# Pre-activation binary convolution on 8 cores: images and result laid out in DRAM transfer by transfer

### What is the reference?

```python
def _L0_conv_ref(x, weight, bias0):
    ma = x + bias0
    ba = jnp.sign(ma)
    scaling = jnp.mean(jnp.abs(weight), axis=(1, 2, 3), keepdims=True)
    bw = jnp.sign(weight) * scaling
    return jax.lax.conv_general_dilated(ba, bw, window_strides=(1, 1), padding=((1, 1), (1, 1)),
                                        dimension_numbers=('NCHW', 'OIHW', 'NCHW'))

def _gn(v, G=32, eps=1e-05):
    B_, C_, H_, W_ = v.shape
    g = v.reshape(B_, G, C_ // G, H_, W_)
    m = jnp.mean(g, axis=(2, 3, 4), keepdims=True)
    s = jnp.var(g, axis=(2, 3, 4), keepdims=True)
    return ((g - m) / jnp.sqrt(s + eps)).reshape(v.shape)

x = x + _L0_conv_ref(_gn(x), weight, bias0)      # x: (32, 128, 56, 56), weight: (128, 128, 3, 3)
```

### What was edited?

The host hands each core its images as one flat array in which each load's [128, s] block is contiguous, in the order of the loads, and takes the result back as one flat array with each store's block contiguous, in the order of the stores. In the kernel only the DRAM side of the transfers differs: a load or a store now covers one contiguous block, where it covered 128 rows that lay 12,544 bytes apart. The SBUF side, the number, order and size of the transfers, and their waits stay. The transfer of weights and bias stays too.

```diff
+def store_at(n):
+    return C * W * sum(end - first for _, _, first, end in STORES[:n])
+
+def by_load(images):
+    import numpy as _np
+    return _np.concatenate([_np.ravel(_np.reshape(images[i], (C, PIX))[:, first * STAT:end * STAT])
+                            for i in range(IMAGES) for first, end in LOADS[i]])
...
-    x_v = x.rearrange("n c h w -> n c (h w)")
-    out_v = out.rearrange("n c h w -> n c (h w)")
+    def block_of(flat, at, size):
+        return flat[at:at + C * size].rearrange("(c s) -> c s", c=C)
...
                 sp.dma_start(image_rows(i, first * 8, end * 8).rearrange("c h w -> c (h w)"),
-                             x_v[i, :, first * STAT:end * STAT]).then_inc(x_loaded[i][q], 16)
+                             block_of(x, C * (i * PIX + first * STAT), (end - first) * STAT)).then_inc(x_loaded[i][q], 16)
...
-                sp.dma_start(out_v[i, :, first * W:end * W],
+                sp.dma_start(block_of(out, store_at(n), (end - first) * W),
                              image_rows(i, first, end).rearrange("c h w -> c (h w)")).then_inc(stored, 16)
...
-    x = nc.dram_tensor("x", (IMAGES, C, H, W), F32, kind="ExternalInput").ap()
+    x = nc.dram_tensor("x", (IMAGES * C * PIX,), F32, kind="ExternalInput").ap()
...
-    out = nc.dram_tensor("out", (IMAGES, C, H, W), F32, kind="ExternalOutput").ap()
+    out = nc.dram_tensor("out", (IMAGES * C * PIX,), F32, kind="ExternalOutput").ap()
```

More of the change, by code:

```diff
@@ L68, with from_stores @@
 WARM_UP = (14, 8)
+def store_at(n):
[4 more added lines that the diff above has]
+                            for i in range(IMAGES) for first, end in LOADS[i]])
+def from_stores(flat):
+    import numpy as _np
+    images = _np.empty((IMAGES, C, H, W), flat.dtype)
+    for n, (i, bottom, first, end) in enumerate(STORES):
+        rows = flat[store_at(n):store_at(n) + C * W * (end - first)]
+        images[i, :, bottom * HALF + first:bottom * HALF + end] = _np.reshape(rows, (C, end - first, W))
+    return images
 def preact_binary_conv(nc, x, weight, out):
-    x_v = x.rearrange("n c h w -> n c (h w)")
-    out_v = out.rearrange("n c h w -> n c (h w)")
+    def block_of(flat, at, size):
+        return flat[at:at + C * size].rearrange("(c s) -> c s", c=C)
     ctx = ExitStack()
@@ L215, in load, with store @@
                 sp.dma_start(image_rows(i, first * 8, end * 8).rearrange("c h w -> c (h w)"),
-                             x_v[i, :, first * STAT:end * STAT]).then_inc(x_loaded[i][q], 16)
[L218 to L221, removed]
+                             block_of(x, C * (i * PIX + first * STAT), (end - first) * STAT)).then_inc(x_loaded[i][q], 16)
+            def store(n):
+                i, bottom, first, end = STORES[n]
+                for m in range(len(PIECES)):
+                    if any(j == i and a < end and first < b for c in range(*PIECES[m]) for j, a, b in rows_of(c)):
+                        sp.wait_ge((top_out, bottom_out)[bottom][m], 1)
                 first, end = first + bottom * HALF, end + bottom * HALF
-                sp.dma_start(out_v[i, :, first * W:end * W],
+                sp.dma_start(block_of(out, store_at(n), (end - first) * W),
                              image_rows(i, first, end).rearrange("c h w -> c (h w)")).then_inc(stored, 16)
@@ L230, in _ @@
                         sp.dma_start(w_and_bias[:, :], weight).then_inc(w_loaded, 16)
-            for half_rows in STORES:
-                store(*half_rows)
+            for n in range(len(STORES)):
+                store(n)
             sp.wait_ge(stored, len(STORES) * 16)
@@ L644 @@
     by_channel = _np.concatenate([by_channel, bias_column, unused], axis=1)
-    maps = [{"x": images[k * IMAGES:(k + 1) * IMAGES], "weight": by_channel} for k in range(CORES)]
+    maps = [{"x": by_load(images[k * IMAGES:(k + 1) * IMAGES]), "weight": by_channel} for k in range(CORES)]
     r = _run(nc, maps, core_ids=list(range(CORES)))
-    return _np.concatenate([r.results[k]["out"] for k in range(CORES)], axis=0)
+    return _np.concatenate([from_stores(r.results[k]["out"]) for k in range(CORES)], axis=0)
```

### Where does the old version spend its time?

The page is one execution under the profiler, slowest core; times in us unless marked ns, Lnnn a source line. Parts: engine busy times, 40 slices in busy tenths (PEclk is TensorE's granted clock), DMA queues, the critical chain, the costliest instruction groups (busy, mean ns, idle before and its releaser), DMA issues.

```text
span 55.5 us, 681 instructions; the slowest of 8 cores (54.1 to 55.5 us)
## 1 busy us (share of the span) xinstructions
PE 39.8 (72%) x211; PEld 33.4 (60%) x211; DVE 42.3 (76%) x82; ACT 33.1 (60%) x46; POOL 14.4 (26%) x37
## 2 busy tenths in 40 slices
PE   0006998059279929996979999999999999990000
PEld 0007997059168729865948779688887787760000
DVE  0247267655999897999999996999998798999200
ACT  4600000034999960999999979979599897190000
POOL 5896000003004987000353000495000530000000
PEclk9999999999999999999999999999999999999655
DMA  0699799999999999993200404038999969999980
GB/s 0 145 305 250 190 242 278 310 322 297 290 340 289 346 314 358 338 337 119 76 13 4 161 0 163 3 120 334 400 380 329 389 226 378 367 358 331 353 251 0
DMA packets 6482, 13.47 MB, mean 243 GB/s; under 512 B 720, under 2 KB 4304, under 8 KB 6480
## 3 DMA queue, kind: packets, MB, share of 16 engines
q1 hardware_dynamic: 6480, 13.45, 75.1%
HBM read 7.02 MB, written 6.42 MB: 242 GB/s over the span
## 4 chain that ended last, share of the span: by engine, by line
PE 39%; DVE 17%; DMA 14%; POOL 9%; ACT 7%; SPq 3%; issue 3%; DVEq 1%
PE psum L593 33%; DMA image<-x 14%; DVE chunk_stats L408 7%; POOL w_abs L282 7%; PE psum L571 4%; DVE packed L446 3%; SPq L215 3%; POOL std L273 2%; ACT w_abs L316 2%; DVE image L451 2%; ACT sign L320 2%; ACT sign L335 2%; ACT taps L311 1%; DVE channel L415 1%; PE psum L559 1%
## 5 line engine op out<-in xcount | busy, mean ns | idle before, releaser
L593 PE MATMUL psum<-packed,taps 128*128 128x448 f32 (+1 forms) x135 | 30.4, 373 | 3.0 <-DVE packed L446 2.6
L593 PEld LDWEIGHTS psum<-packed,taps 128*128 128x128 f32 x135 | 23.8, 189 | 6.7 <-DVE packed L446 3.7
L408 DVE BATCH_NORM_STATS2 chunk_stats<-image 128x6 f32<-128x448 f32 x28 | 15.8, 613 | 3.5 <-DMA image<-x 3.5
L548 PE MATMUL psum<-same_group 128*128 128x128 f32 x44 | 6.8, 322 | 4.6 <-DMA image<-x 4.6
L548 PEld LDWEIGHTS psum<-same_group 128*128 128x128 f32 x44 | 6.5, 235 | 4.6 <-POOL same_group L261 4.6
L446 DVE SCALAR_TENSOR_TENSOR packed<-sign 128x896 fp32r<-128x896 f16 (+3 forms) x10 | 8.8, 878 | 0.3
L339 ACT ACTIVATE rounded<-psum 128x448 f32<-128x448 f32 (+2 forms) x12 | 7.2, 600 | 2.8 <-PE psum L593 2.7
L451 DVE SCALAR_TENSOR_TENSOR image<-psum,scale,image 128x448 f32<-128x448 f32 (+2 forms) x11 | 8.4, 777 | 0.6 <-PE psum L571 0.5
L335 ACT ACTIVATE sign<-image,offset 128x1568 f16<-128x1568 f32 (+1 forms) x6 | 8.3, 1402 | 0.0
L320 ACT ACTIVATE sign<-image,offset 128x392 f16<-128x392 f32 (+3 forms) x8 | 5.7, 755 | 3.2 <-DVE offset L434 3.2
L311 ACT ACTIVATE taps<-w_and_bias 128x384 fp32r<-128x384 f32 x3 | 1.5, 513 | 9.8 <-DMA w_and_bias<-weight 9.8
(11 more groups left out here) (35 smaller groups left out, 16.6 us busy)
## 6 DMA issues: line engine op xcount, KB each, us to landing
image<-x SPq DMA_DIRECT2D x11, 448.0 KB, 12.1
out<-image SPq DMA_DIRECT2D x16, 224.0 KB, 3.4
image<-x SPq DMA_DIRECT2D x6, 224.0 KB, 9.6
out<-image SPq DMA_DIRECT2D x3, 448.0 KB, 3.1
out<-image SPq DMA_DIRECT2D x6, 112.0 KB, 3.2
out<-image SPq DMA_DIRECT2D x2, 336.0 KB, 3.1
w_and_bias<-weight SPq DMA_DIRECT2D x1, 584.0 KB, 8.9
```

Source lines behind the costliest of these rows:

```text
L408: ins = nc.vector.bn_stats(chunk_stats[i][:, c, :], image_rows(i, c * 8, (c + 1) * 8).rearrange("c h w -> c (h w)"))
L548: nc.tensor.matmul(psum[:, BANKS - 1, 0:C], same_group[:, :], same_group[:, :], start=True, stop=True)
L593: ins = nc.tensor.matmul(psum[:, c % BANKS, 0:columns(n)], taps[:, t, :], window(c, t), start=t == 0, stop=t == TAPS - 1, skip_group_check ...
```

### How long did it take before?

| what | value |
|---|---|
| median of 3 runs | 57.07 us |
| the profiled execution's own time | 57.51 us |
| its span, slowest core (core 1) | 55.5 us |
| spans of the eight cores | 54.1 to 55.5 us |
| PE, DVE, ACT, POOL busy | 72%, 76%, 60%, 26% of the span |
| bytes moved | 13.47 MB, mean 243 GB/s |
| chain that ended last, by engine | PE 39%, DVE 17%, DMA 14%, POOL 9%, ACT 7% |
| image loads, issue to landing (448 KB / 224 KB) | median 12.1 / 9.6 us |
| result stores, issue to landing (224 KB) | median 3.4 us |

### Did it help?

The edit saved 0.74% of the run time.

The kernel with the change takes 56.69 us (median of 20 runs, 56.22 to 58.19) against 57.06 us for the kernel before (20 runs on the same chip, 56.76 to 57.57). The ratio is 0.9926, with a 95% interval of 0.9901 to 0.9951. The ratios, and the mean spans further on, are of undisturbed executions alone, but the one profiled execution of the new kernel was a disturbed one (57.19 us; cores 3 and 5 had a granted clock of 0.64 and 0.78 in 15 to 20 us), so its start and its stages are read here from core 4, whose clock was not cut there, and all else as medians or means of the eight cores.

What follows compares the result with a forecast made beforehand. The prediction took the kernel as bound by loads at the start, TensorE and VectorE between, and the store drain at the end. From 57.07 us it took 0.3 for quicker loads and nothing for stores: 56.8 us, range 56.2 to 57.4.

Steps and rivals of the forecast that it cites:

- nothing for the stores at the end: Drain of stores after the arithmetic: named as a bound of the kernel, but counted as no gain from the change.
- quicker loads: Start, wait for image 0: reads 5% quicker cut 0.4 us from 7.76 us, of which 0.3 us was counted.
- 369 GB/s for a full share: Stretch of stores: 236 GB/s at 64% DMA share, scaled to a full share; loads ran at 310 to 318 GB/s.
- list of what stays: All transfers: their number, bytes and the row one partition receives (1,792 or 3,584 bytes) were said to stay unchanged.
- Between its ends: 28.7 to 50 us: TensorE and VectorE carry the chain, DMA engines only 64% busy, so faster transfers buy nothing.
- The feared other side: Loads: contiguous blocks crowd one part of DRAM, reads 5% slower, 57.07 + 0.4 = 57.5 us; chance of slower 0.22.

### Why was the prediction right in its number and wrong in its cause?

**The number.** 56.8 us was forecast, 0.3 us below the kernel before. The kernel takes 56.69 us, 0.37 us below, a ratio of 0.9926 (0.9901 to 0.9951). The forecast was faster, and faster it is.

**The main cause that the runs show: where the rows of the stores begin in DRAM.** In the old layout 13 of the 27 stores wrote rows that began 128 bytes beyond a multiple of 256; in blocks of their own nearly all rows begin at a multiple of 256. At the end, when the stores stand in a queue, the old kernel's cores moved a mean of 363 GB/s in 47 to 52 us and the new one's 374, with the DMA engines busy throughout in both. The stretch from the last arithmetic to the end fell from 3.21 to 2.96 us. Changing the stores alone gave a ratio of 0.9941 (0.9897 to 0.9985), that is 0.34 us with an interval of 0.09 to 0.59; by the steadier mean span of the cores it was 0.17 ± 0.04 us of 0.33 ± 0.05. So the stores give a gain that is clear of noise, about half of the whole or more. The same contiguous blocks moved by 128 bytes made the kernel slower than before (ratio 1.0057, 1.0017 to 1.0096; 358 GB/s; 3.38 us at the end). With rows as far apart as in the old layout but begun at multiples of 256 the cores moved 373 GB/s, at a ratio of 0.9965 (0.9931 to 1.0) and a mean span 0.22 ± 0.05 us below that of before. So of the two things that a block changes for a store, the place where rows begin carries the gain, and lying together alone does not.

**The step that failed: "nothing for the stores at the end".** The prediction named the drain (the stores that are left when the arithmetic ends) as one of the two places where the kernel is bound, counted 0.3 us for quicker loads, and put the stores there at nothing without giving a reason. The runs showed 0.34 us (0.09 to 0.59) for the stores and 0.15 us, not told from nothing, for the loads. It had worked out 369 GB/s for a full share of the DMA engines over 28.7 to 50 us and compared the loads' 310 to 318 with it, so it looked for slack in the loads alone; but that stretch mixes stores that run alone with the drain. Its own list of what stays (count, bytes, size of a row) left out something else that changed for the stores: the start address of each row. That the number came out is in part luck: a term for the loads that was too large stood in for one that was missing.

**The loads: direction plausible, size not shown.** The prediction assumed a 5% quicker read, worth 0.4 us on the wait for image 0, of which it counted 0.3. With the loads alone contiguous the ratio was 0.9974 (0.9934 to 1.0014), 0.15 us at the middle and not told from nothing; the mean span of the cores fell by 0.11 us with an error of 0.06. The 1,792-byte packets of image 0 took a mean of 107 to 108 ns in the two kernels with contiguous loads and 117 to 127 ns in the six without. The middle one took 74 ns in all eight: what differs is how many are long (28 to 31 of a core's 384 over 200 ns, against 33 to 39). But that didn't reach the chain where it can be seen: the statistics of image 0 were complete at 10.46 and 10.49 us (medians of the cores) with contiguous loads, and at 10.40 to 10.72 without. Packets of 3,584 bytes from 12 us on took 172 to 176 ns in all. Where rows begin can't be what helped the loads, as every row of every load began at a multiple of 256 in the old layout too.

**Between its ends,** the prediction said, the kernel is bound by its arithmetic and gains nothing from faster transfers. Nothing speaks against it: TensorE was busy 21.23 of 21.30 us from 28.7 to 50 us before, on the slowest core. The last VectorE instruction ended at 51.51 us against 51.65, in one execution each, two cores of the new kernel held back by their clock; it doesn't divide those 0.14 us between the loads and the middle.

**The feared other side**, contiguous blocks that crowd one part of DRAM and make reads 5% slower, did not appear in either kernel with contiguous loads (ratios of 0.9926 and 0.9974). But the time does rise above that of before with contiguous blocks of stores that begin 128 bytes off.

**What the Trainium skill says of it.** The Trainium skill, "DMA: Bandwidth & Descriptors", section "How a descriptor splits into AXI transactions", says by the vendor's account, and of reads, that a descriptor is split into accesses of up to 256 bytes that must begin at multiples of 256, so that the first access of one begun elsewhere is used only in part. By that rule, an estimate from the page, a row of 1,792 bytes is 7 accesses on a boundary and 8 off it. The runs agree in direction for writes (at the end, packets of up to 87.2 ns where all these rows are off the boundary, 74 to 80 ns where all are on it), but not as a price of each row: stores that ran alone took 75 to 77 ns in either place, and in the kernel before the late stores on the boundary (80.0 to 85.8 ns) were no quicker than those off it (76.0 to 84.5). The Trainium skill, "Perfetto Trace Analysis", section "Contiguity and DMAs", says that contiguity counts only within a partition's line in SBUF. For the stores the runs agree: scattered rows with aligned starts ran at 373 GB/s, contiguous ones at 374. For the loads the shorter packets at the start (a mean of 107 to 108 against 117 to 127 ns) speak against it, and the time is too close to say.

**What stays open:** whether the loads give anything in the time, why their first packets are quicker, and whether lying together adds a little to the aligned stores (tails of 2.96 and 3.09 us). In all kernels with aligned stores every second row of 1,792 bytes begins at a multiple of 256 that is not one of 512, so whether 512 would be better still wasn't tried. Why unaligned rows cost only late is open as well, and how the gain divides between stores and loads is known no closer than by the intervals above.

### What carries over to other kernels?

When a layout changes, write down the start address of each row in DRAM, modulo 256, for both layouts, before arguing about contiguity. If a kernel ends in a drain of stores with the DMA engines full, look at its GB/s there and not only at the share: at a share of 1 the stores moved 363 GB/s before and 374 after, and that was the gain shown here. And test "contiguous" by shifting the contiguous block: it is one constant, and here it turned the gain into a loss (ratio 1.0057, 1.0017 to 1.0096), which settled that lying together was not enough.

### What did the runs show of the hardware that was not expected?

The cost of unaligned rows is hidden until a core's stores stand in a queue. In all kernels, the second store of 1,792-byte rows took 76.9 to 77.1 ns a packet and the first 74.9 to 75.1, whether their starts were aligned or not, and the difference of up to 10 ns came only in the last nine stores, where each core moved about 350 GB/s or more.

There it is not a little more for every row but a lot more for some. Of the 896 packets of this size that a core sends in the last nine stores, 88 took over 100 ns in the kernel before and 95 with the shifted blocks, but 2 in the new kernel and 16 with scattered, aligned rows; the middle packet took 75.2, 77.8, 74.4 and 74.0 ns.

What other cores do seems to matter, though no run tried it. By the time stamps in each trace four cores begin within 0.7 us of each other, and the other four at least 0.29 ms after them. In 47 to 52 us of their own spans the four that begin together moved a mean of 354 GB/s against 362 for the rest with shifted blocks, and 363 against 371 with the loads alone contiguous (errors of 0.5 to 1.8), but 374 against 375 in the new kernel and 373 against 373 with scattered, aligned rows. So the traces don't show all eight cores storing at the same moment.

A 75 ns packet of 1,792 bytes on 16 engines is 382 GB/s (1,792 x 16 / 75), so by this estimate the 374 GB/s of the aligned drain leave only 2% to gain with rows of this size.
